# A third row buffer in the first pass of stage two of a quantised attention and feed-forward kernel, with another order of work

### What does this kernel compute?

```python
x = x + matmul(fake_quant(layernorm(x)), fake_quant(ctx))        # stage one
x_flat = layernorm(x).reshape(-1, H).astype(bfloat16)            # stage two
qg, sg = dynamic_quant(x_flat, inv_gate)      # row * inv, scale = max|.|/127, round
qu, su = dynamic_quant(x_flat, inv_up)
gate_out = (qg @ w_gate.T) * sg * s_wgate
up_out   = (qu @ w_up.T)   * su * s_wup
inter = clip(silu(gate_out) * up_out, -10, 10).astype(bfloat16)
qi, si = dynamic_quant(inter, inv_inter)
x = x + (qi @ w_down.T) * si * s_wdown        # stage three
```

### What was edited?

In pass one there are three row buffers in place of two; the third takes the place that `inv_up` holds in pass two, so that `inv_up` is loaded only when tile 14 has been rounded. `h_bf16(n + 3)`, ScalarE's bf16 row, stands at the head of step `n`, ahead of the rounding of job `n + 2`; before, `h_bf16(n + 4)` stood behind it. The loads of the up weights stand behind the transpose of a step and two steps later, and their absolute sums and splits move one or two steps later. In pass two job `n + 2` is quantised and rounded ahead of the quantisation of the intermediate row, and ScalarE's part of the weight split comes last in its step.

```diff
--- before.py
+++ after.py
@@ -68,7 +68,7 @@
         acc = at("ctx_colacc", 194, [P, 4, CW], fp16)
         colb = at("col_bias", 198, [P, 4, CW], fp32)
 
-        xs = [at("x2_and_xs_even", c0, [P, D], fp32), at("x2_and_xs_odd", c1 + 8, [P, D], fp32)]
+        xs = [at(f"x2_and_xs{i}", kb, [P, D], fp32) for i, kb in enumerate((c0, c1 + 8, c1))]
         invg_b = at("inv_gate_b", c0 + 8, [P, D], fp32)
         hbu = [at(f"h_again{s}", c0 + 8 + 4 * s, [P, D], bf16) for s in range(2)]
         invu_b = at("inv_up_b", c1, [P, D], fp32)
@@ -141,7 +141,7 @@
         scale_step, wsc_ready, hi_done, lo_done = sem("scale_step"), sem("wsc_ready"), sem("hi_done"), sem("lo_done")
         swgu_in, swd_in, sw_scaled = sem("swgu_in"), sem("swd_in"), sem("sw_scaled")
         invg_in, invu_in, invi_in = sem("invg_in"), sem("invu_in"), sem("invi_in")
-        x2_loaded = [sem("x2_loaded_even"), sem("x2_loaded_odd")]
+        x2_loaded = [sem(f"x2_loaded{i}") for i in range(3)]
         hb_ready, hb_stored, xs_ready = sem("hb_ready"), sem("hb_stored"), sem("xs_ready")
         hbu_loaded = [sem("hbu_loaded0"), sem("hbu_loaded1")]
         q_step, rq_ready, q8_written, q16_ready = sem("q_step"), sem("rq_ready"), sem("q8_written"), sem("q16_ready")
@@ -188,15 +188,20 @@
         DVE_ROUNDS, DVE_SMOOTHS = 3, 2
 
 
-        def x2_ahead(n):
-            return n + 4 if n + 4 < NT else None
-
-
-        abs_at = {1: ((2, 0), (2, 1)), 2: ((2, 2), (2, 3)), 4: ((3, 0), (3, 1)), 5: ((3, 2), (3, 3)),
+        def row_buffer(n):
+            return n % 3 if n < NT - 1 else n % 2
+
+
+        def row_buffer_free(n):
+            if n < 3:
+                return 0
+            return n - 2 if n < NT - 1 else NT - 2 if n == NT - 1 else NT - 3 if n == NT else n - 1
+
+
+        abs_at = {3: ((2, 0), (2, 1)), 4: ((2, 2), (2, 3)), 5: ((3, 0), (3, 1)), 6: ((3, 2), (3, 3)),
                   19: ((4, 0), (4, 1), (5, 0), (5, 1)), 21: ((6, 0), (6, 1), (7, 0), (7, 1))}
-        scale_at = {6: 2, 20: 3, 22: 4}
-        split_at = {7 + g: (2, g) for g in range(4)}
-        split_at.update({11 + g: (3, g) for g in range(4)})
+        scale_at = {7: 2, 20: 3, 22: 4}
+        split_at = {8 + g: (2 + g // 4, g % 4) for g in range(8)}
         split_at.update({22 + g: (4 + g // 2, g % 2) for g in range(8)})
         group_of = (0, 1, 2, 2, 3, 3, 4, 4)
         group_granules = ((0, 4), (4, 8), (8, 16), (16, 20), (20, 24))
@@ -282,12 +287,12 @@
                 sp.dma_start(raw[:, raw_unit(p, g), :], src).then_inc(w_loaded[granule_no(p, g)], 16)
 
             def load_x2(t):
-                if t < 2:
-                    sp.wait_ge(pe_done, chunk_end[4 + t])
-                else:
-                    sp.wait_ge(q8_written, t - 1)
+                if t < 3:
+                    sp.wait_ge(pe_done, chunk_end[4 + min(t, 1)])
+                else:
+                    sp.wait_ge(q8_written, row_buffer_free(t))
                 sp.wait_ge(x2_stored[t % 8], stored(t))
-                sp.dma_start(xs[t % 2][:, :], x2_d[t * P:(t + 1) * P, :]).then_inc(x2_loaded[t % 2], 16)
+                sp.dma_start(xs[row_buffer(t)][:, :], x2_d[t * P:(t + 1) * P, :]).then_inc(x2_loaded[row_buffer(t)], 16)
 
             def load_hb(n):
                 t = n - NT
@@ -375,35 +380,16 @@
             sp.wait_ge(abs_done, 8)
             sp.dma_start(swgu_b.rearrange("p a b -> p (a b)"), sw_gu.partition_broadcast(P)).then_inc(swgu_in, 16)
             load_x2(1)
+            load_x2(2)
             transpose_q(0)
-            load_x2(2)
             store_x2(13)
             store_x2(15)
-            transpose_q(1)
             load_x2(3)
             store_x2(14)
-            sp.wait_ge(pe_done, chunk_end[7])
+            transpose_q(1)
+            load_x2(4)
             for n in range(JOBS):
-                if n == 0:
-                    load_w(2, 0)
-                    load_w(2, 1)
-                elif n == 1:
-                    load_w(2, 2)
-                    load_w(2, 3)
-                elif n == 2:
-                    sp.wait_ge(x2_stored[15 % 8], 32)
-                    load_w(3, 0)
-                    load_w(3, 1)
-                elif n == 3:
-                    for g, m in ((2, 13), (3, 14)):
-                        sp.wait_ge(x2_stored[m % 8], 32)
-                        load_w(3, g)
-                elif n == 5:
-                    sp.dma_start(invu_b[:, :], inv_up.partition_broadcast(P)).then_inc(invu_in, 16)
-                elif n == 7:
-                    sp.wait_ge(abs_done, 16)
-                    sp.dma_start(invi_b[:, :], inv_inter.partition_broadcast(P)).then_inc(invi_in, 16)
-                if n + 4 < NT:
+                if 1 <= n and n + 4 < NT:
                     load_x2(n + 4)
                 elif NT + 2 <= n + 4 < JOBS:
                     load_hb(n + 4)
@@ -415,6 +401,26 @@
                     transpose_q(n + 2)
                 if n + 4 in (NT, NT + 1):
                     load_hb(n + 4)
+                if n == 2:
+                    load_w(2, 0)
+                    load_w(2, 1)
+                elif n == 3:
+                    load_w(2, 2)
+                    load_w(2, 3)
+                elif n == 4:
+                    sp.wait_ge(x2_stored[15 % 8], 32)
+                    load_w(3, 0)
+                    load_w(3, 1)
+                elif n == 5:
+                    for g, m in ((2, 13), (3, 14)):
+                        sp.wait_ge(x2_stored[m % 8], 32)
+                        load_w(3, g)
+                elif n == 8:
+                    sp.wait_ge(abs_done, 16)
+                    sp.dma_start(invi_b[:, :], inv_inter.partition_broadcast(P)).then_inc(invi_in, 16)
+                elif n == NT - 4:
+                    sp.wait_ge(q8_written, NT - 1)
+                    sp.dma_start(invu_b[:, :], inv_up.partition_broadcast(P)).then_inc(invu_in, 16)
                 if n == NT - 1:
                     load_gate(0, 0)
                     load_gate(0, 1)
@@ -538,7 +544,7 @@
                 else:
                     act.wait_ge(xs_ready, t)
                     act.wait_ge(hb_stored, 16 * t)
-                nc.scalar.activation(hb[:, :], xs[t % 2][:, :], ACT.Identity, bias=b2[:, t % 2:t % 2 + 1],
+                nc.scalar.activation(hb[:, :], xs[row_buffer(t)][:, :], ACT.Identity, bias=b2[:, t % 2:t % 2 + 1],
                                      scale=a2[:, t % 2:t % 2 + 1]).then_inc(hb_ready, 1)
                 act.wait_ge(hb_ready, t + 1)
                 act.dma_start(hb_d[t * P:(t + 1) * P, :], hb[:, :]).then_inc(hb_stored, 16)
@@ -546,7 +552,7 @@
             def round_q(n):
                 act.wait_ge(rq_ready, n + 1)
                 act.wait_ge(q16_ready, n)
-                nc.scalar.activation(q8[:, :], xs[n % 2][:, :], ACT.Identity, bias=0.0,
+                nc.scalar.activation(q8[:, :], xs[row_buffer(n)][:, :], ACT.Identity, bias=0.0,
                                      scale=rq[:, n % 2:n % 2 + 1]).then_inc(q8_written, 1)
 
             def cast_q(n):
@@ -608,23 +614,22 @@
             cast_q(1)
             h_bf16(2)
             silu(0, 0)
-            h_bf16(3)
             for n in range(JOBS):
                 t = n - NT
                 if 1 <= n <= NT:
                     silu(n - 1, 1)
-                if n in split_at:
-                    w_hi(*split_at[n])
-                if t >= 1:
-                    cast_qi(t - 1)
+                if n + 3 < NT:
+                    h_bf16(n + 3)
                 if n + 2 < JOBS:
                     if n + 2 >= DVE_ROUNDS:
                         round_q(n + 2)
                     cast_q(n + 2)
+                if t >= 1:
+                    cast_qi(t - 1)
                 if 0 < n < NT:
                     silu(n, 0)
-                if x2_ahead(n):
-                    h_bf16(x2_ahead(n))
+                if n in split_at:
+                    w_hi(*split_at[n])
                 for p, g in abs_at.get(n, ()):
                     w_abs(p, g)
             cast_qi(NT - 1)
@@ -671,11 +676,11 @@
                     src, row = hb, invg_b
                 else:
                     pool.wait_ge(hbu_loaded[n % 2], 16 * ((n - NT) // 2 + 1))
-                    pool.wait_ge(q8_written, n - 1)
+                    pool.wait_ge(q8_written, row_buffer_free(n))
                     if n == NT:
                         pool.wait_ge(invu_in, 16)
                     src, row = hbu[n % 2], invu_b
-                nc.gpsimd.tensor_tensor(xs[n % 2][:, :], src[:, :], row[:, :], ALU.mult).then_inc(xs_ready, 1)
+                nc.gpsimd.tensor_tensor(xs[row_buffer(n)][:, :], src[:, :], row[:, :], ALU.mult).then_inc(xs_ready, 1)
 
             def adjust(g):
                 (m, c), j = groups[g], chunk_of[g]
@@ -781,10 +786,10 @@
                 row_stats(X[m], mv1[:, 2 * m:2 * m + 2], m)
 
             def ln2_stats(t):
-                dve.wait_ge(x2_loaded[t % 2], 16 * (t // 2 + 1))
```

(17 more changed lines are left out.)

### Where does the old version spend its time?

How to read it: one execution, slowest core, us unless ns; L and a number is a source line. 1 busy time by engine, 2 the same in 40 slices (tenths; PEclk the granted TensorE clock), 3 DMA queues, 4 the chain that set the end, 5 groups by cost and what they waited for, 6 DMA issues and landing times.

```text
span 1037.4 us, 11523 instructions
## 1 busy us (share of the span) xinstructions
PE 938.1 (90%) x4316; PEld 421.9 (41%) x4316; DVE 639.6 (62%) x922; ACT 410.5 (40%) x306; POOL 292.5 (28%) x253
## 2 busy tenths in 40 slices
PE   1899998999976979697788999999999999999998
PEld 0444444444432424243333444443444444444443
DVE  5775485456884243354657479999999644444444
ACT  3655286375432646454465335553443000000000
POOL 1328556344444323242435322322310000000000
PEclk9899999999998989999999999999999999999999
DMA  8796868939559775545337488534436965663122
GB/s 354 262 402 177 315 273 316 371 93 346 234 184 338 252 229 178 182 138 166 117 125 182 127 288 268 158 91 122 112 92 160 328 232 183 183 183 132 81 81 82
DMA packets 139032, 211.00 MB, mean 203 GB/s; under 512 B 104544, under 2 KB 104544, under 8 KB 121824
## 3 DMA queue, kind: packets, MB, share of 16 engines
q1 hardware_dynamic: 127312, 159.40, 48.5%
q10 hardware_dynamic: 11664, 50.86, 12.8%
HBM read 130.55 MB, written 54.53 MB: 178 GB/s over the span
## 4 chain that ended last, share of the span: by engine, by line
PE 41%; DVE 23%; DMA 12%; ACT 11%; issue 8%; POOL 4%; ACTq 1%; SPq 0%; DVEq 0%; POOLq 0%
PE ps L1089 21%; PE ps L1077 12%; PE ps L1057 6%; DVE small_operands L767 5%; DMA ctx_stage<-in_ctx 5%; DMA x_and_xs_odd<-x_scratch 4%; DVE w_slots L834 3%; DMA x_and_xs_even<-x_scratch 3%; ACT h_bf L541 2%; DVE small_operands L847 2%; ACT q_i L549 2%; DVE inter L882 2%; ACT abs_junk_late L517 2%; PE ps L1026 1%; ACT w_slots L531 1%
## 5 line engine op out<-in xcount | busy, mean ns | idle before, releaser
L1077 PE MATMUL ps<-w_slots,qT_even 128*128 128x512 f16 x1024 | 238.4, 396 | 41.3 <-issue 27.9
L1077 PE MATMUL ps<-w_slots,qT_odd 128*128 128x512 f16 x1024 | 224.9, 380 | 19.6 <-issue 17.3
L1057 PE MATMUL ps<-ctx_slot,q1T 128*128 128x512 f16 x1024 | 228.2, 384 | 8.1 <-DVE q1T L747 6.2
L1089 PE MATMUL ps<-w_slots,qiT 128*128 128x512 f16 x1024 | 221.2, 379 | 0.0
L1077 PEld LDWEIGHTS ps<-w_slots,qT_even 128*128 128x128 f16 x1024 | 103.2, 101 | 175.7 <-issue 50.8
L1077 PEld LDWEIGHTS ps<-w_slots,qT_odd 128*128 128x128 f16 x1024 | 99.7, 98 | 143.7 <-issue 21.6
L1057 PEld LDWEIGHTS ps<-ctx_slot,q1T 128*128 128x128 f16 x1024 | 100.6, 99 | 130.4 <-DVE q1T L747 6.9
L1089 PEld LDWEIGHTS ps<-w_slots,qiT 128*128 128x128 f16 x1024 | 100.2, 98 | 120.8
L907 DVE SCALAR_TENSOR_TENSOR down_tmp<-ps,small_operands,down_scales_b 128x512 f32<-128x512 f32 x64 | 48.0, 750 | 118.8 <-PE ps L1089 118.8
L685 POOL TENSOR_TENSOR x_tile<-x_tile,col_bias 128x512 f32<-128x512 f32 x64 | 89.1, 1415 | 33.2 <-DVE x_tile L793 29.7
L834 DVE SCALAR_TENSOR_TENSOR w_slots<-w_raw,small_operands,w_slots 128x1024 f16<-128x1024 f32 x48 | 87.9, 1831 | 6.6 <-ACT w_slots L531 4.1
(11 more groups left out here) (95 smaller groups left out, 752.1 us busy)
## 6 DMA issues: line engine op xcount, KB each, us to landing
ctx_stage<-in_ctx ACTq DMA_DIRECT2D x32, 1024.0 KB, 7.5
w_raw<-in_w_gu SPq DMA_DIRECT2D x16, 1024.0 KB, 8.8
x_tile<-x_scratch SPq DMA_DIRECT2D x16, 1024.0 KB, 7.2
x_tile<-in_x SPq DMA_DIRECT2D x15, 1024.0 KB, 9.2
out_x<-x_tile SPq DMA_DIRECT2D x15, 1024.0 KB, 5.1
x_scratch<-x_tile SPq DMA_DIRECT2D x12, 1024.0 KB, 8.0
x_and_xs_even<-x_scratch SPq DMA_DIRECT2D x8, 1024.0 KB, 5.1
x_and_xs_odd<-x_scratch SPq DMA_DIRECT2D x8, 1024.0 KB, 5.0
```

Source lines behind the costliest of these rows:

```text
L1057: last = nc.tensor.matmul(ps[:, bank(g), :], q1T[m][:, k, :], ctx_s[j % 4][:, k, :], start=(k == 0), stop=(k == KT - 1))
L1077: last = nc.tensor.matmul(ps[:, bank(S2 + i), :], qT[n % 2][:, k, :], wsl[:, unit(p, k // 4), hl, k % 4, :], start=(k == 0 and hl == 0), s ...
L1089: last = nc.tensor.matmul(ps[:, bank(S3 + i), :], qiT[t % 8][:, k, :], wsl[:, unit(4 + c, k // 4), hl, k % 4, :], start=(k == 0 and hl == ...
```

### What were the times without the change?

| what | value |
|---|---|
| time, median of 3 runs | 1041.69 us (1039.71 to 1044.06) |
| the profiled execution | 1039.12 us, its span 1037.4 us, granted clock 0.977 |
| TensorE matmuls busy | 938.1 us, 90% |
| VectorE, ScalarE, GpSimd busy | 639.6, 410.5, 292.5 us |
| 300 to 350 us: TensorE, VectorE, ScalarE, GpSimd busy | 40.6, 25.3, 15.8, 18.7 us; DMA share 0.87 |
| 500 to 550 us: the same | 37.7, 28.3, 29.7, 16.3 us; DMA share 0.49 |
| 600 to 650 us: the same | 50.0, 42.2, 25.9, 12.6 us; DMA share 0.83 |
| 700 to 750 us: the same | 47.2, 48.6, 21.5, 15.9 us; DMA share 0.42 |

### What happened to the run time?

New time over old: 0.9496, so faster.

The changed kernel takes 989.67 us as the median of 4 runs (987.59 to 991.39), the kernel before 1042.26 us in the same comparison: a ratio of 0.9496, 95% interval 0.9465 to 0.9528, so 52.6 us less. The profiled execution took 988.11 us, with a span of 986.4 us.

What follows compares the result with a forecast made beforehand. Stage two was taken as bound by TensorE at 13.8 us a step, losing 64 us in pass one to a row-buffer loop and 12 us in pass two. 1041.7 - 46 - 3 = 993 us, 8 times in 10 between 979 and 1012.

Steps and rivals of the forecast that it cites:

- The loss in pass one would fall from 64 us to 15 to 20 us: Pass one of stage two: TensorE's lost time falls from 64 us to 15 to 20 us, a gain of about 46.
- The first two jobs as before: Start of pass one: the first two jobs lose as much as before, part of the remaining 15 to 20 us.
- Row block 2, loaded early, would remove most of the idle time before job 2: Start of pass one: loading row block 2 early should remove most of TensorE's idle time ahead of job 2.
- ScalarE's own work, 11 to 12.5 us a step: Pass one: ScalarE's silu, row, rounding, cast and split or abs take about 11 to 12.5 us a step, under 13.8.
- Some microseconds lost where the up weights are loaded: Pass one: some microseconds lost in steps where up weights go ahead of a row load, within the remaining 15 to 20.
- The gain was put down to the buffer: Pass one: a third buffer makes the 18.3 us loop span two steps, so it no longer limits; gain about 46 us.
- Pass two would gain 3 us: Pass two, which loses 12 us: rounding ahead of the split frees ScalarE, though GpSimd may hold other VectorE work; gain about 3.
- The danger named, a VectorE operation held by 5 us in each step of pass one: Pass one: a VectorE operation held some 5 us behind GpSimd makes each step 18.8 us; kernel ends at about 1049 us.

### Why was the prediction right, and where steps of it were wrong?

The forecast was 993 us (979 to 1012); the kernel took 989.67 us, from 1042.26. The main cause of the 52.6 us: in pass one the load of a row block waited for the rounding of the block two before it, with the bf16 row of the block in between on ScalarE, a loop of 18.3 us a turn where it was read (17.8 us a step as the mean of pass one) against TensorE's 13.8. With a third row buffer the load waits for the block three before, and the loop spans two steps. With that buffer alone the kernel took 994.65 us, 47 us less, and pass one fell from 285.2 to 237.5 us.

**The loss in pass one would fall from 64 us to 15 to 20 us.** It fell to 13.7 us (234.7 - 221.0). Of the 64 us before, 47.7 us were TensorE's idle times ahead of jobs 1 to 15, and 14.5 us were eight jobs that ran 15.3 to 16.7 us in place of 13.97, behind such idle times. Both went with the gaps, and taking the loss as a whole, rather than the idle times alone, was right. The Trainium skill, Perfetto Trace Analysis, Optimization Strategy, says that the same gap repeating on the engine that should be saturated can mean too few buffers. The runs agree: with the third buffer alone the repeating gaps of pass one are gone from job 6 on.

**"The first two jobs as before."** This step was wrong. Job 1 waited 11.35 us where it had waited 1.70, and then ran 16.11 us; between 294 and 330 us the mean granted clock was 0.81. Its transpose took 12.3 us from issue to landing, not 4.3, because the change puts a row load and a tile store, 2 MB, ahead of it in the queue. With the transpose put first it took 4.3 us, and job 1 waited 1.71. That cost little in the end, since job 2, which had waited 7.68 us, found its operand ready: it started 41.3 us behind job 0, against 39.0 before. With the transpose first, job 2 waits 5.14 us, pass one is only 2.6 us shorter, and the kernel takes 985.4 us.

**Row block 2, loaded early, would remove most of the idle time before job 2.** In the changed kernel that idle time is gone, but by luck: job 1 was so late that the operand of job 2 was there in time. With the transpose for job 1 put first, job 2 still waits 5.14 us of the 7.68, since VectorE takes its maximum behind the statistics of row block 3, whose load lands 1.1 us after GpSimd has finished the row of job 2. This step was wrong too.

**ScalarE's own work, 11 to 12.5 us a step.** It was a little less, 59.1 us in 80, or 10.2 us a step of 13.8, and the conclusion that ScalarE does not limit the step holds.

**Some microseconds lost where the up weights are loaded.** None were: jobs 2 to 15 follow each other at 13.8 us. This error and that on the first two jobs were small and of opposite sign.

**The gain was put down to the buffer.** It is the stronger half, but not the only one: the new order with two buffers gave 1013.41 us, 28 us less, and in pass one alone 37.0 us less, against 47.7 us for the buffer alone. With the row directly ahead of the rounding, the absolute sums, the split and the silu are no longer between the two on ScalarE, and a turn of the loop is 14.2 us, or 16.9 us in steps with a weight split, not 18.3. The two remedies act on the same loop, so their gains do not add up: together they take 50.6 us out of pass one.

**Pass two would gain 3 us.** It gained nothing: 232.8 us before, 232.9 after, 232.7 with the old order of pass two put back. The mechanism was seen rightly, that a VectorE operation is held while GpSimd multiplies; that another order would lessen it was wrong. It moved the hold. The timeline after, in pass two, shows which operation it hits now:

```profile
661.53 4.11 POOL L683 TENSOR_TENSOR x_and_xs<-h_again,inv_up_b 128x2048 f32<-128x2048 bf16 x1 [13.41 <-DMA h_again<-h_scratch]
661.61 0.75 DVE L879 SCALAR_TENSOR_TENSOR gate_or_up<-ps,small_operands,gate_up_scales_b 128x512 f32<-128x512 f32 x1
...
662.39 3.80 DVE L887 TENSOR_TENSOR inter<-gate_again,gate_or_up 128x512 bf16<-128x512 f32 x1
...
675.64 4.09 POOL L683 TENSOR_TENSOR x_and_xs<-h_again,inv_up_b 128x2048 f32<-128x2048 bf16 x1 [9.99 <-ACT q_i L555]
...
676.32 3.96 DVE L902 TENSOR_SCALAR qi_i<-gate_or_up,small_operands 128x1024 int8<-128x1024 f32 x1
```

L887 otherwise takes 0.69 us and L902 0.75; both end about 0.55 us after GpSimd does. Before, a split took 4.93 us in place of 1.29. In these steps the hold is 3.1 to 3.6 us wherever it falls, and VectorE, busy 103.3 of 110 us, has no room for it: its step is 16.0 us (676.32 to 692.33, twice L902), and without the 3.2 us of the hold it would be 12.8 us by this sum, under TensorE's 13.8. Earlier in pass two an operation was held too (4.07 us at 571.27, in place of 0.29), and it cost TensorE nothing: it was busy 75 of 75 us from 565 to 640. With GpSimd's multiplication cut to a sixteenth of the row for the last eight jobs, and the rest of these rows left out, the 12 us of pass two were gone (221.0 us, the kernel at 977.07). That the row was merely ready sooner does not explain it: in the changed kernel VectorE takes the maximum of a row 21 us after GpSimd has finished it (665.64 to 686.75).

The Trainium skill, SBUF — State Buffer, Who interferes with whom, says that VectorE and GpSimd share a port pair as an exclusive lock for a whole instruction, and that a VectorE operation with two inputs in SBUF, or a tensor-scalar operation in a 2-port mode, is caught by it, but a reduction is not. The trace agrees for the 3.80 and 3.96 us, and for the evacuation (VectorE's copy of a result out of PSUM) that ran in 0.75 us beside GpSimd. In the kernel before, a maximum that ran wholly beside GpSimd's multiplication (VectorE from 444.19 us, GpSimd from 443.93 to 448.04) took its usual 2.28 us, which agrees too.

**The danger named, a VectorE operation held by 5 us in each step of pass one** (1049 us), did not come true. GpSimd multiplies there too, but from 330 to 497 us only statistics, evacuations and the like ran beside it on VectorE, at their usual length (the statistics at 453.66 us took 2.47 us beside a multiplication that ended at 455.71), and the weight splits came after it. Only two splits were held, by 1.3 and 1.6 us (3.93 us at 500.02 and 4.30 us at 513.39, against 2.67), beside the first multiplications for pass two, and VectorE had room for that: between 450 and 520 us it is busy 40.7 of 70 us.

### What carries over to other kernels?

Write out the loop that frees a buffer, with each engine's fixed order in it, and compare a turn with the period of the engine that should be full. A further buffer divides the turn, a better order shortens it, and once either brings it near the period the other has little left to give. Where VectorE is full and GpSimd works beside it, reordering VectorE's work may only move the hold to the next operation that can be held, as it did here in both orders of pass two; shortening GpSimd's work took it away. Cutting that work into pieces may lessen it: pieces were tried only with work that nobody waits for. And look at what a rearranged start puts into the DMA queue ahead of the transfer that TensorE waits for.

### What was not expected of the hardware?

GpSimd work in four pieces of 512 columns, 5.21 us in sum, held VectorE by 2.2 us a step; one piece of 2048 columns, 4.1 us long and 4.7 us where it met a split, held it by 3.1 to 3.8 us. VectorE came in between the pieces.

The hold goes the other way too: GpSimd's operations on one column take longer while VectorE splits a weight. Before the change the first of them (L660) took 0.20 us at 421.36 and 1.10 us at 457.29, with VectorE's split running from 457.12; these are part of the loop. The timeline of the kernel before shows the second case:

```profile
457.12 2.62 DVE L834 SCALAR_TENSOR_TENSOR w_slots<-w_raw,small_operands,w_slots 128x1024 f16<-128x1024 f32 x2
457.29 1.10 POOL L660 TENSOR_SCALAR small_operands<-small_operands 128x1 f32<-128x1 f32 x1 [9.25 <-DVE small_operands L770]
```

A DMA transpose that lands in 4.3 us took 12.3 us behind 2 MB in the same queue.
